# Placing the causal masks of the second attention later on VectorE, and reordering GpSimd's queue

### What is the reference?

```python
x = layernorm(x + self_attention(x))                 # "A": no mask, no rotation
x = layernorm(x + cross_attention(x, ctx_1024))      # "B": rotated q and k, window of 64, causal
x = layernorm(x + moe(x))                            # router, top 2 of 8 experts, one shared expert

# cross_attention
q, k = rope(query @ q_w.T + q_b) * d ** -0.5, rope(key @ k_w.T + k_b)
scores = where(mask, -inf, q . k in the window)      # key later than query is masked
probs = exp(scores - max) / sum;  ctx = probs @ v;  return ctx @ o_w.T + o_b

# moe
combine = top-2 softmax weights;  h = silu(x @ w1[e]);  y = sum_e combine[e] * (h @ w2[e])
shared = sigmoid(x @ gate_w) * ((silu(x @ gate) * (x @ up)) @ down)
```

### Which lines change?

Of the four masks, those of `q_rows` and `k_block` stay where they were. That of `k_rows` moves into slot 0, after VectorE normalises the context; that of `q_block` is cut into two halves that go into slot 1, one after the normalising and one after the residual and its statistics. TensorE waits for two masks before B0's first scores and for all five before its final scores; SyncE no longer waits for masks. On GpSimd, in slots where w is a B unit, the sum and low part of the rotated q come before the low part of the next input and before the output bias, where they had come after both.

```diff
-ZERO_FILLS = {"A": 5, "B": 4}
+ZERO_FILLS = 5
@@ SyncE
                         if n == 0:
-                            sp.wait_ge(zeroed[a], ZERO_FILLS[a])
                             sp.wait_ge(cleared, CLEARED)
@@ GpSimd, slot(s)
                 if w and w[0] == "B":
                     rope_sum_and_lo(w[1], "k", 1)
+                if w and w[0] == "B":
+                    rope_sum_and_lo(w[1], "q", 2)
                 if after:
                     input_lo(*after)
                 if before and before[0] == "A":
                     add_out_bias(before[1])
-                if w and w[0] == "B":
-                    rope_sum_and_lo(w[1], "q", 2)
@@ TensorE, scores(a, n, t)
                     if n == 0:
-                        pe.wait_ge(zeroed[a], ZERO_FILLS[a])
-                        if a == "B":
+                        if a == "A":
+                            pe.wait_ge(zeroed["A"], ZERO_FILLS)
+                        else:
+                            pe.wait_ge(masked, 2)
                             pe.wait_ge(cleared, CLEARED)
@@ TensorE, t_scores(a, n, t)
+                    if (a, n) == ("B", 0):
+                        pe.wait_ge(masked, 5)
@@ VectorE
+            def place_masks(rows, kind):
+                dve.tensor_copy(rows, masks[:, kind:kind + 1, :].to_broadcast([S, rows.shape[1], S]))\
+                   .then_inc(masked, 1)
+
+            def masks_for_t(part):
+                if part == 0:
+                    place_masks(k_rows["B"][0:S].rearrange("p c (b s) -> p (c b) s", s=S), 0)
+                    return
+                dve.wait_ge(cleared, 1)
+                block = q_block["B"][0:S, part - 1]
+                place_masks(block.rearrange("p x (b s) -> p (x b) s", s=S), 2)
@@ VectorE, slot(s)
                     normalise(*u)
+                if s in (0, 1):
+                    masks_for_t(s)
                 add_experts(s, 1)
                 add_experts(s, 2)
                 if u:
                     add_residual(*u)
                 if s == 0:
                     sum_out_bias()
+                if s == 1:
+                    masks_for_t(2)
@@ VectorE, before slot(0)
             place_masks(q_rows["B"][0:S].rearrange("p c (b s) -> p (c b) s", s=S), 0)
             place_masks(k_block["B"][0:S].rearrange("p c x (b s) -> p (c x b) s", s=S), 1)
-            place_masks(k_rows["B"][0:S].rearrange("p c (b s) -> p (c b) s", s=S), 0)
-            dve.wait_ge(cleared, 1)
-            place_masks(q_block["B"][0:S].rearrange("p c x (b s) -> p (c x b) s", s=S), 2)
```

More of the change, by code:

```diff
@@ L209, in decoder_layer @@
         first_in, wo_in, experts_in = sem("first_in"), sem("wo_in"), sem("experts_in")
-        zeroed, cleared = per_attention("zeroed"), sem("cleared")
+        zeroed, cleared, masked = {"A": sem("zeroedA")}, sem("cleared"), sem("masked")
         warm_written, ident_ready = sem("warm_written"), sem("ident_ready")
@@ L338, in slot @@
                     if n == 0:
-                        sp.wait_ge(zeroed[a], ZERO_FILLS[a])
+                        sp.wait_ge(zeroed["A"], ZERO_FILLS)
                     stack_for_scores(a, n, "q")
@@ L798, in place_v @@
                 if n == 0:
-                    act.wait_ge(zeroed[a], ZERO_FILLS[a])
-                    if a == "B":
+                    if a == "A":
+                        act.wait_ge(zeroed["A"], ZERO_FILLS)
+                    else:
                         act.wait_ge(cleared, CLEARED)
@@ L1183, in weight_lo @@
                    .then_inc(w_split, 1)
-            def place_masks(rows, kind):
-                dve.tensor_copy(rows, masks[:, kind:kind + 1, :].to_broadcast([S, rows.shape[1], S]))\
-                   .then_inc(zeroed["B"], 1)
             def sum_out_bias():
```

### Where does the old version spend its time?

How to read it: one execution, slowest core, us unless ns; L and a number is a source line. 1 busy time by engine, 2 the same in 40 slices (tenths; PEclk the granted TensorE clock), 3 DMA queues, 4 the chain that set the end, 5 groups by cost and what they waited for, 6 DMA issues and landing times.

```text
span 436.7 us, 15845 instructions
## 1 busy us (share of the span) xinstructions
PE 373.0 (85%) x6628; PEld 277.7 (64%) x6628; DVE 335.2 (77%) x934; ACT 222.3 (51%) x400; POOL 172.7 (40%) x167
## 2 busy tenths in 40 slices
PE   3445887778779999999999999999989999897891
PEld 1113756556557677768777777777767788675671
DVE  5599473767557869986998789968998699498883
ACT  3313245535345566556765657574645576715430
POOL 8494172608310714272245424453536150221122
PEclk9966998999889999999999999999999999999997
DMA  6682466944774168335833473339231804000001
GB/s 195 190 251 96 118 232 171 194 128 129 136 191 118 39 139 202 92 109 140 168 104 119 127 149 104 114 113 148 85 99 46 176 19 87 4 2 0 26 1 48
DMA packets 26582, 50.33 MB, mean 115 GB/s; under 512 B 3984, under 2 KB 17296, under 8 KB 24976
## 3 DMA queue, kind: packets, MB, share of 16 engines
q1 hardware_dynamic: 26160, 48.51, 43.5%
q10 hardware_dynamic: 352, 0.82, 0.6%
HBM read 34.37 MB, written 14.68 MB: 112 GB/s over the span
## 4 chain that ended last, share of the span: by engine, by line
PE 50%; DVE 30%; POOL 5%; DMA 5%; issue 5%; ACT 2%; SPq 2%; POOLq 0%; DVEq 0%; ACTq 0%
PE bank L668 10%; PE bank L559 10%; DVE moe L1114 6%; PE bank L605 6%; PE bank L615 5%; PE bank L636 4%; PE bank L495 4%; PE bank L497 3%; PE bank L496 3%; DVE neg_maxB L1002 3%; DMA q_rowsB<-scratch_qB 3%; DVE inv_den L1009 2%; DVE stats L1025 2%; PE bank L550 2%; DVE roped L982 1%
## 5 line engine op out<-in xcount | busy, mean ns | idle before, releaser
L841 ACT ACTIVATE probs<-bank 128x512 f32<-128x512 f32 x128 | 69.5, 596 | 56.1 <-PE bank L559 54.9
L1114 DVE SCALAR_TENSOR_TENSOR moe<-bank,gate,moe 128x128 f32<-128x128 f32 x256 | 71.9, 343 | 12.7 <-PE bank L668 11.5
L668 PEld LDWEIGHTS bank<-w,act_h 128*128 128x128 f32 x576 | 72.2, 191 | 11.5 <-ACT act_h L861 5.1
L861 ACT ACTIVATE act_h<-bank 128x512 f32<-128x512 f32 x72 | 41.4, 591 | 72.2 <-PE bank L497 72.0
L668 PE MATMUL bank<-w,act_h 128*128 128x128 f32 x576 | 75.4, 278 | 2.9 <-ACT act_h L861 2.8
L1002 DVE TENSOR_REDUCE neg_maxA<-bank 128x8 f16<-128x512 f32 x64 | 40.3, 684 | 16.3 <-PE bank L559 16.3
L1002 DVE TENSOR_REDUCE neg_maxB<-bank 128x8 f16<-128x512 f32 x64 | 40.9, 689 | 10.6 <-PE bank L559 10.6
L615 PE MATMUL bank<-probs,den_ones 128*32 128x128 f32 x1024 | 41.2, 276 | 0.1
L405 POOL TENSOR_TENSOR veps<-mean_varA,eps 128x4 f32<-128x4 f32 x8 | 2.8, 345 | 84.1 <-DVE mean_varA L1028 84.1
L636 PE MATMUL bank<-wo,ctx_s 128*64 128x128 f32 x512 | 33.1, 284 | 2.4 <-DVE ctx_s L1018 2.4
L495 PE MATMUL bank<-x2t,w 128*128 128x512 f16 x84 | 33.0, 392 | 2.1 <-ACT v_blockA L806 1.4
(11 more groups left out here) (171 smaller groups left out, 812.2 us busy)
## 6 DMA issues: line engine op xcount, KB each, us to landing
q_rowsA<-scratch_qA SPq DMA_DIRECT2D x8, 384.0 KB
q_blockA<-scratch_qA SPq DMA_DIRECT2D x32, 96.0 KB
k_rowsA<-scratch_kA SPq DMA_DIRECT2D x8, 384.0 KB
k_blockB<-scratch_kB SPq DMA_DIRECT2D x16, 192.0 KB
q_rowsB<-scratch_qB SPq DMA_DIRECT2D x8, 384.0 KB
q_blockB<-scratch_qB SPq DMA_DIRECT2D x16, 192.0 KB
k_rowsB<-scratch_kB SPq DMA_DIRECT2D x8, 384.0 KB
k_blockA<-scratch_kA SPq DMA_DIRECT2D x24, 96.0 KB
```

The lines of the kernel that those rows point to most:

```text
L668: mm = pe.matmul(to[:, t * P:(t + 1) * P], source[:, t * P:(t + 1) * P], w2[:, e, :], start=True, stop=True)
L841: act.activation(probs[:, (TILES * s + t) % RING, half * 512:half * 512 + 512], place["t", a, n, t, half][:, :], ACT.Exp, scale=SCALE)\
L861: act.activation(act_h[:, index % 4, :], place["h", n, e][:, :], ACT.Silu, scale=1 / W_SCALE).then_inc(silu_ready, 1)
L1114: ins = dve.scalar_tensor_tensor(out=moe[:, n % 2, t, :], in0=place["expert", n, e][:, t * P:(t + 1) * P], scalar=gate[:, n % 2, t, column ...
```

### What were the times without the change?

| what | value |
|---|---|
| median of 3 runs | 441.52 us (440.43 to 443.27) |
| the profiled execution | 438.69 us, its span 436.7 us |
| busy share of the span | TensorE 85%, VectorE 77%, ScalarE 51%, GpSimd 40% |
| granted TensorE clock, mean | 0.962 of full speed |
| VectorE idle before it adds the residual, slot 0 / slot 1 | 2.07 us / 5.64 us |
| VectorE's low part of the inverse sums (`inv_lo`), median of 16 | 0.293 us |
| GpSimd idle before `rope_sum` of q, waiting for VectorE's rotation, slots 5, 7, 9, 11 | 0.70 to 0.71 us |
| TensorE in slot 2: wait for `q_rowsB` to land | 2.21 us |

### What was predicted before the run?

The prediction took VectorE, behind two masks, to bound slot 0, with the landing of `k_blockA` the next limit. Its terms, -4.2 + 1.2 - 1.3 + 2.3 = -2.0 us, gave 439.5 us, range 435 to 444.5.

### Did it help?

The kernel now needs 1.3% more time.

The kernel after takes 447.43 us (median of 4 runs, 447.23 to 447.95), against 442.06 us before (4 runs); the ratio is 1.0131, 95% interval 1.0088 to 1.0174. It is slower by 1.3%, or 5.4 us. The profiled execution spans 445.1 us, 8.4 more than that of before, and the mean granted TensorE clock is 0.941 (0.962 before). These 8.4 us overstate the loss by about 3: the profiled execution of before took 438.69 us, less than each of its four timed ones (440.43 to 443.27).

The account below looks back on a forecast made before the run.

Parts of the forecast that it names:

- The hold: Slots 5, 7, 9 and 11: moved GpSimd operations beside VectorE's inverse sums hold the chain about 0.6 us each, +2.3 us.
- the strongest way to a slower kernel: Both inverse-sum operations held behind two GpSimd operations, up to 1.7 us in four slots, clock no sooner: about 444 us.
- Slot 0: Start of kernel: moving two masks removes TensorE's 2.67 us wait and brings its faster clock sooner, 1.5 us; together -4.2 us.
- The masks at their new place: Slots 0 and 1: masks mostly fit waits; second `q_block` half delays slot 2's first maxima about 2 us, +1.2 us.
- The rotated q sooner in slot 3: Slot 3: `rope_sum` starts sooner, so `q_rowsB` ends TensorE's 2.0 us wait earlier, -1.3 us.

### Why was the prediction wrong?

The forecast was 439.5 us, slightly faster; the kernel takes 447.43 us, against 442.06 before, and is 1.3% slower.

**The main cause.** GpSimd's new order puts the low part of the next input and the output bias right behind the rotated q, at the moment when VectorE turns the softmax sums into their inverse. Both of VectorE's short operations, the f16 cast `inv_hi` and the difference `inv_lo`, are then held until the GpSimd operation beside them ends: 0.91 and 1.25 us instead of 0.23 and 0.29. TensorE needs both, and waits. Each of slots 5, 7, 9 and 11 grows by 1.64 us, 6.55 us in all, with TensorE's granted clock full in all of them. With GpSimd's old order put back and the masks left at their new place, the kernel took 437.86 us; with the new order alone and the masks where they had been, 452.14; with both changes, but the two GpSimd operations made to wait until the inverse sums were done, 438.65; with both changes, but the output bias moved back so that one operation was left beside the inverse sums, 441.9, and the four slots grew by 0.68 us each.

The Trainium skill, page "SBUF — State Buffer", section "Who interferes with whom", says that a VectorE instruction with two SBUF inputs contends with a GpSimd instruction that reads SBUF, that casts can enter modes that contend too, and that whoever comes second is blocked until the first ends. The trace agrees: in slot 5 `inv_lo` has two inputs in SBUF and ended 0.15 us after the bias did (156.11 and 155.96), and `inv_hi`, a cast, 0.08 us after the input split. In which mode the cast ran, no trace shows.

**The hold was seen but sized too small: this step failed.** The prediction took "a hold of about 0.6 us each" in four slots, +2.3 us, from one `inv_lo` of 1.12 us instead of 0.29 in slot 3. Measured were 1.64 us each and 6.55 in all. The sum left out that two GpSimd operations come one behind the other, and that there are two VectorE operations to hold. The case that was named as the strongest way to a slower kernel, both operations held for up to 1.7 us in each of the four slots, is what happened. Its price was given as about 444 us; with 1.7 us a slot for the hold and 2.7 us for slot 0, its own terms add up to 441.5 - 2.7 + 1.2 - 1.3 + 6.8 = 445.5, above the stated range. The trace of before had what was needed: in slot 5 GpSimd's `split_qB` ended at 155.50 us and VectorE's reciprocal at 155.75, so two operations of 1.16 and 1.27 us, put right behind `split_qB`, would run from just before `inv_hi` until after `inv_lo`.

**The hold was counted in four slots, and there are eight with a rotated q.** Slots 12 and 13 have one too, each with one of the two GpSimd operations behind it: `inv_hi` took 0.98 us in slot 12 and `inv_lo` 1.25 in slot 13, and the two slots grew by 1.21 us together. In slots 1 and 3 the inverse sums took 0.85 and 0.80 us longer than before, but no loss from it shows in slots 1 to 4 together: 87.01 us, against 87.09 with the masks alone and 88.37 with the new order and the hold taken away. Slots 6, 8 and 10, which have no rotated q, grew by 0.78 us; this goes with the hold (0.82 us with the order alone, 0.16 with the masks alone, 0.22 with the new order and the hold taken away), but which wait carries it is open.

**Slot 0: right.** The forecast was -4.2 us for taking the two masks from VectorE's way: -2.7 for the wait, -1.5 for TensorE's clock rising sooner. With the masks alone slot 0 ended 4.22 us sooner: from its first scores, which began 0.24 us later, to the matmuls at 0.63 us TensorE needed 6.53 us instead of 10.98, without a break. Of the 4.45 us, 2.86 are waits for VectorE's maxima, and the rest is the lower clock level left sooner. In the kernel after it was 3.03 us: `k_blockA`, the new limit, landed at 35.51 us instead of 34.84 with the masks alone (34.60 before), and the clock rose about 0.5 us later. Why it landed later is open.

**The masks at their new place: the sum came out, by luck.** The second half of the mask of `q_block` was to delay the first maxima of slot 2 and so cost 1.2 us. With the masks alone, slots 1 to 4 took 1.24 us longer than before, but TensorE does not wait for those maxima; what it waits for in slot 2 is the landing of `q_rowsB`, as before:

```profile
75.78 0.64 PE L558 MATMUL bank<-k_blockB,q_rowsB 128*64 128x128 f16 x16 [2.07 <-DMA q_rowsB<-scratch_qB]
```

In the kernel after, where `q_rowsB` ends a wait of 0.86 us there instead of 2.21, TensorE does wait for the maxima:

```profile
81.40 0.41 PE L558 MATMUL bank<-k_blockB,q_rowsB 128*64 128x128 f16 x8 [1.78 <-DVE neg_maxB L1006]
```

With the new order alone, and no mask in these slots, that wait stands there too, with 1.17 us, so the mask is not its only cause. The 1.24 us of the masks alone are -1.59, +1.71, +0.32 and +0.80 in slots 1 to 4, and the granted clock went from 0.92 to 1.00 in slot 1 and from 1.00 to 0.92 in slot 2.

**The rotated q sooner in slot 3: nothing was won.** The forecast was -1.3 us, since an earlier `rope_sum` was to make `q_rowsB` land earlier. TensorE's wait for `q_rowsB` at the end of slot 3, first in the kernel before, then in the kernel after:

```profile
118.34 0.64 PE L559 MATMUL bank<-k_blockB,q_rowsB 128*64 128x128 f16 x16 [2.00 <-DMA q_rowsB<-scratch_qB]
117.21 0.64 PE L558 MATMUL bank<-k_blockB,q_rowsB 128*64 128x128 f16 x16 [0.15 <-DMA q_rowsB<-scratch_qB]
```

The wait fell, but not because the rows came sooner. Counted from the start of the slot, `rope_sum` began at 7.87 us instead of 9.32, and yet `q_rowsB` landed at 21.16 instead of 20.81. In between, the low part of q goes to DRAM and is read back: from issuing that write to issuing the read of `q_rowsB` it took 4.64 us (107.17 to 111.81) instead of 2.74 (110.18 to 112.92), and the 1.5 us were gone; why this took longer is open. TensorE waited less because it came later itself: the inverse sums took 2.15 us instead of 1.35, the granted clock of the slot was 0.84 instead of 0.91, and the slot took 21.69 us instead of 19.65. With the new order and the hold taken away, TensorE came sooner and waited 3.37 us at the same place.

**The rest of the difference** is 1.7 us after slot 13. In the kernel after, after a wait of 2.49 us for an expert's activation, TensorE ran at the lower clock (0.63 us for a matmul of 128x512) from 412 to 416 us, and the granted clock of the stretch from 408.98 to 430.29 was 0.92; in the kernel before, after a wait of 2.50 us at the same place, the matmuls took 0.38 us and the clock of the stretch was 1.00. With the new order and the hold taken away this part was long as well (89.3 us against 87.9), but the lower clock fell into another stretch there (0.92 from 370.08 to 390.73 us, 1.00 before), so it is not the hold. All four kernels with the new order have a stretch at 0.91 or 0.92 there that runs at 1.00 in the two with the old order; with one trace of each, what decides it is open.

Summed over slot 0, slots 1 to 4, slots 5, 7, 9 and 11, slots 6, 8 and 10, slots 12 and 13, and the rest: -3.0 + 1.2 + 6.55 + 0.8 + 1.2 + 1.7 = about +8.4 us between the two traces; between the medians it is 5.4, since the profiled execution of the kernel before was about 3 us faster than its median. The forecast had -4.2 for the first, -0.1 for the second and +2.3 for the third, and nothing for the others.

### What carries over to other kernels?

When work moves to another time on GpSimd, list which VectorE operations it will then run beside, and count each of the two-input or casting ones on the critical path as held until the GpSimd operation ends; where a chain of short VectorE operations ran beside a queue of longer GpSimd operations, it lost one hold for each GpSimd operation (0.68 us for one, 1.64 for two). An operation that nobody waits for soon can be held by a semaphore until VectorE's chain is done: here that gave back 8.8 us. When one slot repeats, price the hold in all slots that have it. And before counting a gain for an operation that runs sooner, follow its result to the reader: here it ran 1.5 us sooner and its rows, which go through DRAM, did not land sooner.

### What was not expected of the hardware?

Not every VectorE operation was held. In slot 5 of the kernel after the reciprocal ran from 152.92 to 153.88 us while GpSimd's `split_qB` ran (152.47 to 153.63), and took 0.96 us, as it does in slot 0 of the kernel before with GpSimd idle; its input is in PSUM. The two operations behind it, whose inputs are in SBUF, were held. That the place of the input makes the difference fits both, but no run here changed it alone.

It also works the other way round, and then a very small GpSimd operation is held. GpSimd at the end of slot 1 of the kernel after, at the layer norm of A1, timeline:

```profile
77.64 2.49 POOL L404 TENSOR_TENSOR veps<-mean_varA,eps 128x4 f32<-128x4 f32 x1 [8.97 <-DVE mean_varA L1032]
```

VectorE at that time, timeline:

```profile
77.48 1.19 DVE L1150 COPY q_blockB<-masks 64x4096 f16<-64x4096 f16 x1
78.59 1.48 DVE L1202 SCALAR_TENSOR_TENSOR w<-act_h,w 128x1280 f16<-128x1280 f32 x1
```

The addition on 128x4 elements takes 0.20 us in the 23 other layer norms of this trace, and 2.49 here: it ended at 80.13, when the mask copy and the weight split behind it (80.07) were both done. In the kernel before, where no mask copy stands there, the same addition runs beside the weight split alone (78.77 to 80.23) and ends with it as well:

```profile
78.93 1.35 POOL L405 TENSOR_TENSOR veps<-mean_varA,eps 128x4 f32<-128x4 f32 x1 [9.62 <-DVE mean_varA L1028]
```

It took 2.49 us in all four kernels with the moved mask and 1.35 to 1.36 in the two without it.
